# Gate maxima: first batch broadcast on TensorE with its mask, second batch through DRAM, new engine orders, last output block in halves

### What is the reference?

```python
# layer 1: 4 heads of 128
log_D = where(causal, cs[s] - cs[t], -inf) + igate[t]       # cs: cumulative sum of log sigmoid(f gate)
D = exp(log_D - max_log_D)                                   # max over t, one number for each row s
C = (q @ k.T / sqrt(dh)) * D
h = C / (max(abs(sum(C)), exp(-max_log_D)) + 1e-6) @ v
x = x + layernorm(h) * outnorm_scale
# layer 2: 8 heads of 64, four experts that see 512, 256, 128, 64 features of their 64 tokens
q, k, v = per-expert projections of layernorm(layernorm(x)) ;  a = softmax(q @ k.T * 512**-0.5) @ v
x = x + per-expert projection of a + layernorm(x)
```

### What does the change do?

Of pair 0 only batch 0 is spread by TensorE, head by head, and the causal mask is added in PSUM by a second matmul (identity times mask). ScalarE's exponential reads it from PSUM; VectorE's step sel0 is gone. Batch 1 of pair 0 takes the way of the other pairs: stored to DRAM, loaded back, masked on GpSimd. The selector is smaller and is built later in GpSimd's order, and VectorE's bias rows (bias) come earlier. The first output block (o.0) of each pair starts with the operands that are ready first. The second output block of the last pair is made in two halves in two banks, added and stored half by half. All five orders in PLAN are new.

```diff
     "tensor": """
-        0.warm.17 0.xt.0.0 0.xt.0.1 0.xt.1.0 0.xt.1.1 0.spare.2 1.xt.0.0 0.gate 1.xt.0.1 1.xt.1.0 0.gsum 1.xt.1.1 1.gate 0.sx.0.0 1.gsum 0.bc.0 0.cols
-        0.bc.1 0.sx.0.1 0.sx.0.2 0.sx.0.3 0.u.0.0 0.sx.1.0 0.u.0.1 0.sx.1.1 0.u.0.2 0.u.0.3 0.sx.1.2 0.u.1.0 0.sx.1.3 0.u.1.1 0.u.1.2 0.u.1.3 1.sx.0.0
-        2.xt.0.0 1.cols 2.xt.0.1 2.spare.14 2.xt.1.0 2.xt.1.1 2.gate 1.u.0.0 1.sx.0.1 2.gsum 1.sx.0.2 1.sx.0.3 1.sx.1.0 1.sx.1.1 1.sx.1.2 1.spare.2
+        0.warm.17 0.xt.0.0 0.xt.0.1 0.warm.4 0.xt.1.0 0.xt.1.1 1.xt.0.0 0.gate 1.xt.0.1 1.xt.1.0 0.gsum 1.xt.1.1 1.gate 0.sx.0.0 1.gsum 0.bc.0 0.cols
+        0.bc.1 0.sx.0.1 0.bc.2 0.sx.0.2 0.u.0.0 0.bc.3 0.sx.0.3 0.u.0.1 0.sx.1.0 0.u.0.2 0.sx.1.1 0.u.0.3 0.sx.1.2 0.u.1.0 0.sx.1.3 0.u.1.1 0.u.1.2
+        0.u.1.3 1.sx.0.0 2.xt.0.0 1.cols 2.xt.0.1 2.spare.14 2.xt.1.0 2.xt.1.1 2.gate 1.u.0.0 1.sx.0.1 1.sx.0.2 1.sx.0.3 1.sx.1.0 2.gsum 1.sx.1.1
...
     "vector": """
-        0.xs.0 0.xs.1 1.xs.0 0.gw 1.xs.1 2.xs.0 0.lsg 0.scan 2.xs.1 1.lsg 0.sel0.0.0 0.sel0.0.1 0.sx.0.0 0.sel0.1.0 0.sx.0.1 0.sx.0.2 1.scan 0.sx.0.3
+        0.xs.0 0.xs.1 1.xs.0 1.xs.1 0.bias 0.gw 2.xs.0 0.lsg 0.scan 2.xs.1 0.sx.0.0 0.sx.0.1 1.lsg 0.sx.0.2 1.scan 0.sx.0.3 0.sx.1.0 0.ustat.0.0
...
     "gpsimd": """
-        0.maxsel 0.xs.0 0.xs.1 1.xs.0 1.xq.0 1.xs.1 1.xq.1 2.xs.0 2.xs.1 2.xq.0 1.sel.0 2.xq.1 0.tail_a 1.sel.1 0.rs 0.xn.0 0.xn.1 3.xs.0 3.xq.0
+        0.xs.0 0.xs.1 1.xs.0 1.xq.0 1.xs.1 1.xq.1 0.maxsel 2.xs.0 2.xs.1 0.sel.1 2.xq.0 1.sel.0 2.xq.1 0.tail_a 1.sel.1 0.rs 0.xn.0 0.xn.1 2.sel.0
...
     "sync": """
-        0.ldx.0 0.ldx.1 1.ldx.0 1.ldx.1 0.gatec 0.vecs 0.ldkx.0 0.ldkx.1 1.ldkx.0 2.ldx.0 1.ldkx.1 0.ldw.0 2.ldx.1 0.ldxr 0.ldvx.0 1.ldxr 0.ldvx.1
-        1.ms 2.ldkx.0 1.mb.0 1.ldvx.0 2.ldkx.1 0.ldw.1 1.mb.1 1.ldvx.1 3.ldx.0 0.ldw.2 3.ldx.1 3.ldkx.0 2.ldvx.0 3.ldkx.1 2.ldvx.1 2.ms 2.mb.0 2.mb.1
+        0.ldx.0 0.ldx.1 1.ldx.0 0.vecs 1.ldx.1 0.ldkx.0 0.gatec 0.ldkx.1 1.ldkx.0 2.ldx.0 1.ldkx.1 0.ldvx.0 0.ldvx.1 2.ldx.1 0.ms 0.mb.1 0.ldxr 1.ms
+        0.ldw.0 1.mb.0 1.mb.1 2.ldkx.0 2.ldkx.1 1.ldvx.0 1.ldvx.1 1.ldxr 0.ldw.1 0.ldw.2 3.ldx.0 3.ldkx.0 2.ms 3.ldkx.1 2.mb.0 3.ldx.1 2.ldvx.0 2.mb.1
...
@@ Banks.free @@
                     if p == 0:
-                        self.eng.wait_ge(sel0_ready, h + 1)
+                        self.eng.wait_ge(dec_ready, h + 1)
...
@@ sync @@
             def st(p, k):
+                if k == 1 and p == PAIRS - 1:
+                    sp.wait_ge(half_added, 1)
+                    sp.dma_start(out_d[p, 0, 0:TE, :, 0:S], xr[p % 2][0:TE, 0:G:T, 0:S]).then_inc(stored[p % 2], 16)
+                    sp.wait_ge(o_added, 2 * p + k + 1)
+                    sp.dma_start(out_d[p, 0, 0:TE, :, S:D], xr[p % 2][0:TE, 0:G:T, S:D]).then_inc(stored[p % 2], 16)
+                    return
...
@@ vector @@
-            def sel0(p, b, k):
-
-                dve.wait_ge(bc_filled, b + 1)
-                rows = attn[b][:, k].rearrange("p (h q) -> p h q", h=2)
-                tile = mb[b][:, 2 * k:2 * k + 2]
-                dve.tensor_tensor(tile[:, :, 0:S], rows, max_mask.unsqueeze(1).broadcast_to([P, 2, S]), ALU.add)
-                dve.tensor_tensor(tile[:, :, S:3 * P], rows[:, :, P:S], max_mask[:, 0:P].unsqueeze(1).broadcast_to([P, 2, P]), ALU.add).then_inc(sel0_ready, 1)
...
@@ scalar, dec @@
-                if p == 0:
-                    act.wait_ge(sel0_ready, 2 * b + h // 2 + 1)
+                tile, col = mb[(PB * p + b) % NMB][:, h], b * NH + h
+                if p == 0 and b == 0:
+                    act.wait_ge(bc_filled, h + 1)
+                    rows = attn[h // 2][:, h % 2]
                 else:
-                    act.wait_ge(sel_ready, 2 * p - 1 + b)
...
-                act.activation(tile[:, 0:S], tile[:, 0:S], ACT.Exp, bias=g_col[p % 2][:, 0, col:col + 1], scale=-1.0)
...
+                    act.wait_ge(sel_ready, 2 * p + b)
+                    rows = tile
+                act.activation(tile[:, 0:S], rows[:, 0:S], ACT.Exp, bias=g_col[p % 2][:, 0, col:col + 1], scale=-1.0)
...
@@ tensor @@
-            def bc(p, b):
+            def bc(p, h):
                 pe.wait_ge(rows_ready, 1)
                 pe.wait_ge(max_sel_ready, 1)
-                for h in range(NH):
-                    ins = mm(attn[b][:, h // 2, (h % 2) * S:(h % 2 + 1) * S], max_sel[:, b * NH + h], g_rows[:], True, True)
-                ins.then_inc(bc_filled, 1)
+                dst = attn[h // 2][:, h % 2]
+                mm(dst[:, 0:S], max_sel[:, h], g_rows[:], True, False)
+                mm(dst[:, 0:P], ident[:], max_mask, False, True)
+
+                mm(dst[:, S:3 * P], max_sel[:, h], g_rows[:, P:S], True, False)
+                mm(dst[:, S:3 * P], ident[:], max_mask, False, True).then_inc(bc_filled, 1)
...
             def o(p, k):
...
                 if k == 0:
+                    mm(dst[:], ones_r[1][:], ob_r[:], True, False)
+                    pe.wait_ge(a_ready, 2 * p + 1)
+                    mm(dst[:, 0:S], a0[:, P:2 * P], wo[:, 0, 0:S], False, False)
                     for b in range(PB):
-                        late = dst[:, S + b * P:S + (b + 1) * P]
-                        ins = mm(late, a0[:, S + b * P:S + (b + 1) * P], wo[:, 0, 0:P], False, True)
+                        late = slice(S + b * P, S + (b + 1) * P)
+                        mm(dst[:, late], a0[:, late], wo[:, 0, 0:P], False, True)
+                    pe.wait_ge(a_ready, 2 * p + 2)
+                    full(mm(dst[:, 0:S], a1[:, P:2 * P], wo[:, 1, 0:S], False, True))
+                    return
+                inputs = [a0[:, 0:P], a1[:, 0:P], a23[:, 0], a23[:, 1]]
+
+                parts = [(dst, slice(0, D))]
+                if p == PAIRS - 1:
+                    parts = [(dst, slice(0, S)), (attn[0][:, 0], slice(S, D))]
+                    pe.wait_ge(exp_done, 4 * PAIRS)
+                for half, part in parts:
+                    mm(half[:, part], ones_r[0][:], ob_r[:, part], True, False)
+                    for c, tokens in enumerate(inputs):
+                        ins = mm(half[:, part], tokens, wo[:, c, part], False, c == C - 1)
+                    if part.stop < D:
+                        ins.then_inc(half_filled, 1)
                 full(ins)
```

More of the change, by code:

```diff
@@ new lines @@
+        3.sx.1.2 3.u.1.1 3.sx.1.3 3.u.1.2 2.k.0 3.u.1.3 2.q.0 2.k.1 2.s.0.0 4.cols 2.k.2 2.v.0 2.q.1 2.v.1 2.k.3 2.v.2 5.xt.0.0 2.s.0.1 5.xt.0.1
+        4.sx.0.0 2.v.3 2.s.1.0 2.s.1.1 3.nt.0 4.sx.0.1 3.nt.1 4.u.0.0 4.sx.0.2 4.u.0.1 3.q.0 3.k.0 3.q.1 5.xt.1.0 3.k.1 5.xt.1.1 2.pt.0.0 3.k.2
+        4.sx.0.3 2.pt.0.1 3.k.3 2.pt.0.2 3.s.0.0 5.gate 3.s.0.1 2.pt.0.3 4.u.0.2 2.pt.1.0 5.gsum 2.pt.1.1 4.sx.1.0 2.pt.1.2 4.u.0.3 2.pt.1.3 2.pv.0
+        3.s.1.0 2.pv.1 3.s.1.1 4.sx.1.1 2.o.0 5.cols 2.o.1 4.u.1.0 3.v.0 3.pt.0.0 4.u.1.1 3.v.1 4.sx.1.2 3.pt.0.1 4.sx.1.3 4.u.1.2 3.pt.0.2 4.u.1.3
@@ new lines @@
+        3.dec.0.0 3.dec.0.1 2.u.1.3 1.pt.0.1 1.v.1 1.v.2 1.pt.0.2 1.v.3 1.pt.0.3 4.xt.0.0 1.pt.1.0 4.xt.0.1 1.pt.1.1 4.xt.1.0 1.pt.1.2 1.pt.1.3
+        4.xt.1.1 3.dec.0.2 3.dec.0.3 3.dec.1.0 1.pv.0 4.gate 3.dec.1.1 1.pv.1 3.dec.1.2 3.u.0.0 4.gsum 3.dec.1.3 3.u.0.1 3.u.0.2 2.nt.0 3.u.0.3
+        3.u.1.0 2.nt.1 4.lsg 3.u.1.1 3.u.1.2 2.k.0 3.u.1.3 2.q.0 2.k.1 2.k.2 4.cols 2.v.0 2.s.0.0 2.v.1 2.q.1 2.k.3 2.v.2 4.dec.0.0 5.xt.0.0 4.dec.0.1
+        2.s.0.1 5.xt.0.1 2.v.3 3.nt.0 3.nt.1 4.u.0.0 2.s.1.0 4.dec.0.2 2.s.1.1 3.q.0 4.u.0.1 3.k.0 5.xt.1.0 3.q.1 5.xt.1.1 2.pt.0.0 3.k.1 3.k.2
@@ new lines @@
+        4.v.0 5.u.1.3 4.q.0 4.v.1 6.cols 4.k.1 6.dec.0.0 6.dec.0.1 4.s.0.0 7.xt.0.0 4.v.2 4.q.1 4.k.2 7.xt.0.1 4.v.3 6.dec.0.2 4.k.3 7.xt.1.0
+        6.dec.0.3 7.xt.1.1 6.u.0.0 4.s.0.1 5.nt.0 5.nt.1 4.pt.0.0 7.gate 4.s.1.0 4.s.1.1 6.dec.1.0 5.q.0 5.k.0 4.pt.0.1 5.q.1 5.k.1 4.pt.0.2 6.u.0.1
+        4.pt.0.3 7.gsum 5.k.2 4.pt.1.0 7.lsg 6.dec.1.1 5.k.3 4.pt.1.1 4.pt.1.2 5.s.0.0 6.u.0.2 4.pt.1.3 5.s.0.1 4.pv.0 4.pv.1 5.s.1.0 7.cols 6.dec.1.2
+        6.dec.1.3 5.s.1.1 7.dec.0.0 6.u.0.3 5.pt.0.0 7.dec.0.1 6.u.1.0 7.dec.0.2 5.v.0 5.v.1 7.dec.0.3 6.u.1.1 5.pt.0.1 6.u.1.2 5.pt.0.2 6.u.1.3
@@ new lines @@
+        0.sx.1.1 0.ustat.0.1 0.ustat.0.2 0.sx.1.2 0.ustat.0.3 0.sx.1.3 0.ustat.1.0 0.ustat.1.1 0.ustat.1.2 0.ustat.1.3 0.tail_a 0.cen.0 1.sx.0.0
+        0.cen.1 0.nrm.0 0.nrm.1 0.x1s.0 0.x1s.1 1.sx.0.1 1.sx.0.2 2.lsg 1.sx.0.3 1.sx.1.0 1.sx.1.1 1.ustat.0.0 1.sx.1.2 2.scan 1.sx.1.3 1.ustat.0.1
+        1.ustat.0.2 1.ustat.0.3 1.ustat.1.0 3.xs.0 1.ustat.1.1 1.ustat.1.2 1.ustat.1.3 1.tail_a 1.cen.0 1.cen.1 1.nrm.0 1.x1s.0 1.nrm.1 1.x1s.1
+        0.s.0.0 2.sx.0.0 0.s.0.1 0.pn.0.0 0.pn.0.1 2.sx.0.1 3.xs.1 0.s.1.0 2.sx.0.2 0.s.1.1 2.sx.0.3 0.pn.1.0 0.pn.1.1 2.sx.1.0 1.s.0.0 1.s.0.1 3.lsg
@@ new lines @@
+        2.pn.0.1 4.sx.0.0 4.sx.0.1 2.s.1.1 2.pn.1.0 4.sx.0.2 6.xs.0 4.ustat.0.0 4.sx.0.3 3.s.0.0 2.pn.1.1 5.lsg 4.sx.1.0 3.s.0.1 5.scan 3.s.1.0
+        3.pn.0.0 3.s.1.1 2.o.0 4.ustat.0.1 3.pn.0.1 4.sx.1.1 6.xs.1 3.pn.1.0 2.o.1 4.sx.1.2 4.ustat.0.2 4.sx.1.3 4.ustat.0.3 3.pn.1.1 4.ustat.1.0
```

(51 more changed lines are left out.)

154 lines of the change are left out of this document (62 added, 92 removed).

### What did one profiled run look like?

How to read it: one execution, slowest core, us unless ns; L and a number is a source line. 1 busy time by engine, 2 the same in 40 slices (tenths; PEclk the granted TensorE clock), 3 DMA queues, 4 the chain that set the end, 5 groups by cost and what they waited for, 6 DMA issues and landing times.

```text
span 459.1 us, 9208 instructions
## 1 busy us (share of the span) xinstructions
PE 438.7 (96%) x3046; PEld 333.3 (73%) x3046; DVE 291.4 (63%) x853; ACT 296.8 (65%) x805; POOL 230.0 (50%) x413
## 2 busy tenths in 40 slices
PE   5999989999999999999999989999999999999994
PEld 5678777588776597678776678678766878587562
DVE  6499998765459876752566987640377869522222
ACT  3655664788877453896678744786778643786940
POOL 7525557668254655376058196338154057842320
PEclk9899999999999999999999999999999999999999
DMA  7979853400275138400067268000038050000033
GB/s 263 351 240 288 289 159 109 156 14 22 75 233 180 46 127 261 165 2 0 13 201 249 93 178 269 14 1 0 1 109 258 3 166 19 3 1 0 1 92 93
DMA packets 48547, 54.46 MB, mean 119 GB/s; under 512 B 2235, under 2 KB 34035, under 8 KB 48500
## 3 DMA queue, kind: packets, MB, share of 16 engines
q1 hardware_dynamic: 48500, 53.87, 36.2%
HBM read 45.41 MB, written 8.45 MB: 117 GB/s over the span
## 4 chain that ended last, share of the span: by engine, by line
PE 64%; DVE 16%; POOL 8%; DMA 5%; issue 3%; ACT 1%; SPq 1%; DVEq 0%; POOLq 0%; ACTq 0%
PE gen L833 48%; PE attn L833 8%; DVE xr L646 5%; PE gen L993 5%; POOL xn L494 3%; DMA x_in<-in_x 2%; DVE stat L652 2%; DVE um L633 2%; DMA out<-xr 2%; POOL r L478 1%; POOL u_rs L469 1%; DVE stat L555 1%; PE gen L844 1%; DMA xr<-in_x 1%; DVE mb L592 1%
## 5 line engine op out<-in xcount | busy, mean ns | idle before, releaser
L513 POOL TENSOR_SCALAR prob<-prob,p_inv 128x256 f32<-128x256 f32 x128 | 59.0, 480 | 92.0 <-DVE p_inv L667 91.7
L799 ACT ACTIVATE prob<-attn,neg_max 128x256 f32<-128x256 f32 x128 | 59.0, 485 | 9.4 <-DVE neg_max L662 9.3
L662 DVE TENSOR_REDUCE neg_max<-attn 128x4 f32<-128x1024 f32 x32 | 38.8, 1217 | 37.4 <-PE attn L833 37.4
L833 PE MATMUL gen<-n,wk 128*128 128x256 f32 (+1 forms) x320 | 60.9, 338 | 0.2 <-ACT n L696 0.2
L833 PE MATMUL gen<-wv,n 128*128 128x512 f32 x128 | 60.3, 595 | 0.0
L592 DVE SCALAR_TENSOR_TENSOR mb<-gen,mb 128x384 f32<-128x384 f32 x56 | 30.7, 552 | 41.8 <-PE gen L833 36.4
L693 ACT ACTIVATE prob_t<-gen 128x512 f32<-128x512 f32 (+1 forms) x72 | 40.8, 580 | 19.7 <-PE gen L993 17.3
L833 PE MATMUL gen<-vx,mb 128*128 128x129 f32 x384 | 52.8, 276 | 0.7 <-DVE mb L592 0.7
L833 PEld LDWEIGHTS gen<-n,wk 128*128 128x128 f32 x320 | 49.0, 191 | 6.0 <-issue 1.4
L833 PEld LDWEIGHTS gen<-vx,mb 128*128 128x128 f32 x384 | 48.5, 192 | 6.4 <-issue 4.5
L833 PE MATMUL gen<-xq_t,kx_t 128*128 128x256 f32 x224 | 46.7, 333 | 0.9 <-DVE mb L592 0.9
(11 more groups left out here) (127 smaller groups left out, 823.5 us busy)
## 6 DMA issues: line engine op xcount, KB each, us to landing
kx_t<-in_ctx_t SPq DMA_DIRECT2D x16, 512.0 KB, 6.7
xr<-in_x SPq DMA_DIRECT2D x8, 1024.0 KB, 5.6
vx<-in_ctx SPq DMA_DIRECT2D x32, 256.0 KB, 5.2
x_in<-in_x SPq DMA_DIRECT2D x14, 512.0 KB, 3.9
mb<-m_rows SPq DMA_DIRECT2D x14, 512.0 KB, 4.8
out<-xr SPq DMA_DIRECT2D x8, 512.0 KB, 2.9
out<-xr SPq DMA_DIRECT2D x16, 256.0 KB, 3.7
xn<-in_x SPq DMA_DIRECT2D x2, 512.0 KB, 7.1
```

Of the source, the lines that this page charges most:

```text
L513: ins = pool.tensor_scalar(prob[:, b, s, u], prob[:, b, s, u], p_inv[:, b, j, u, i:i + 1], 1.0, ALU.mult, ALU.mult)
L662: dve.tensor_reduce(neg_max[:, b, j].rearrange("p u i -> p (u i)"), attn[n % 2][:].rearrange("p u (i k) -> p u i k", i=2), AX.X, ALU.max, ...
L799: ins = act.activation(prob[:, b, 2 * j + i, u], attn[n % 2][:, u, i * S:(i + 1) * S], ACT.Exp, bias=neg_max[:, b, j, u, i:i + 1], accum_o ...
L833: return pe.matmul(dst, lhs, rhs, start=first, stop=last, skip_group_check=True)
```

### What were the times without the change?

| | before |
|---|---|
| median of 3 runs | 461.47 us |
| the profiled execution's own time | 460.95 us |
| its span in the profile | 459.1 us |
| TensorE matmul busy | 438.7 us (96%), 3046 instructions |
| TensorE weight load busy | 333.3 us (73%) |
| VectorE busy | 291.4 us (63%) |
| ScalarE busy | 296.8 us (65%) |
| GpSimd busy | 230.0 us (50%) |

### What did the forecast say?

TensorE was taken to set the pace from about 26 us, leaving only some 20 us idle to win. Terms 1.2 + 1.2 - 0.5 - 0.4 + 1.0 + 0.5 + 1.9 = 4.9 us gave 456.5 us, range 452.5 to 461.0.

### Did it help?

New time over old: 1.0046, so close to no change.

| | before | after |
|---|---|---|
| median | 461.24 us (17 runs, 459.89 to 463.91) | 463.94 us (17 runs, 461.28 to 464.96) |
| ratio, 95% interval | | 1.0046 [1.0026, 1.0065] |
| the profiled execution's own time, its span | 460.95, 459.1 us | 462.73, 460.8 us |
| mean granted clock in that span | 0.996 | 0.995 |
| TensorE, VectorE, ScalarE, GpSimd busy in it | 438.7, 291.4, 296.8, 230.0 us | 440.2, 293.7, 297.6, 232.1 us |

The account below looks back on a forecast made before the run.

Parts of the forecast that it names:

- The reordered steps themselves I leave at zero.: Middle of the kernel: the changed orders of the steps were counted as neither gain nor loss, 0 us.
- The start: Start of the kernel, up to the first decays: gains of 1.2 and 1.2 us, less 0.5 and 0.4.
- the later selector: Start, GpSimd: building the broadcast's selector behind the second pair's scaling frees up to 1.7 us, counted as 1.2.
- the mask additions: Start, before the first decay: mask additions leave VectorE and TensorE's added mask costs less, a gain of 1.2 us.
- the longer broadcast: Start, TensorE: the broadcast has 2,560 columns for 2,048, a loss of 0.5 us.
- The masked rows of the second batch: Start, way through DRAM: masked rows at about 29 us, roughly when ScalarE finishes the first batch; minus 0.4 for the wait.
- case for the other side: Small store queues behind large loads, second batch's rows 4 us late, new orders open some 2 us of waits: about 462.5.
- The middle: TensorE's 5.6 us of waits for normalized rows: VectorE loses about 4.4 us of mask work, a gain of 1.0 us.
- The fillers: Middle, TensorE: dropped filler matmuls gain 0.5 us.
- The end: End of the kernel: earlier first output block, halved last addition and smaller last store, together a gain of 1.9 us.
- the earlier start of the last block: End, TensorE: the first output block begins before the last ScalarE copy, waited for 1.18 us; a gain of 1.0 us.
- the halved addition: End: the last addition of 1.38 us halves to 0.7, a gain of 0.7 us.

### Why was the prediction wrong?

The forecast was 456.5 us, 4.9 us less than before. Measured were 463.94 us for 461.24, ratio 1.0046 [1.0026, 1.0065].

**The main cause.** The new orders of the steps cost more than the new end of the kernel gains. With three places of these orders put right (the gate weights on VectorE ahead of the bias rows, two copies on ScalarE ahead of decays that need GpSimd's mask, and GpSimd's scalings of pairs 4 and 7 ahead of its part of pair 5's normalization) the changed kernel took 460.47 us where it took 463.6 as it was, on the same chip, 12 runs each, ratios to the kernel before 0.9989 [0.9974, 1.0005] and 1.0057 [1.0032, 1.0082]. That is 3.1 us. The new output step alone in the kernel before took 2.3 us off (458.7 for 460.98, ratio 0.9945 [0.9926, 0.9964], 4 runs). How the 3.1 us divide among the three places isn't settled: two of them undone alone gave 1.0035 and 1.0033 with wide intervals, the third no gain.

**The step that failed** is "The reordered steps themselves I leave at zero." The forecast priced what the diff adds and removes and took five hand-written orders as neutral. They decide which instruction an engine is held behind:

- VectorE's bias rows were taken to move to an idle stretch. It was idle, but the gate weights stood behind them, and behind the statistics of pair 1's second batch, whose rows arrived at 10.67 us; the weights came at 14.51 us instead of 10.46, and TensorE waited 1.78 us for them. With the weights ahead of the bias rows they came at 12.78, held by the load of the gate constants, which the new order of transfers had moved back: the bias rows were less than half of the delay.
- On ScalarE two copies that TensorE needs stood behind decays that need GpSimd's mask. At 55 us TensorE waited 1.86 us where it had waited 0.67 before; with the copies ahead it was 1.12.
- In pair 5, GpSimd's scalings ran beside VectorE's normalization, whose groups took 2.88 and 3.01 us for some 2.2. The normalized rows came 3.1 us later than before, part of it a lag from earlier pairs, and TensorE waited 2.03 us. With GpSimd's steps earlier the first group took 2.15 us again, the second still 3.01, and the wait was 0.98 us.

**The clock came on top of the waits.** About half of the 3.1 us goes with TensorE's granted clock: its mean over the runs rose from 0.9924 to 0.9959 when the three places were undone, 0.0035 x 461 = 1.6 us. That the other half is waiting is inferred. In the traces the clock fell to 1.2 GHz for 3.4 us during or within about 1 us after waits of 1.8 to 2.7 us, in a kernel whose TensorE is busy 96% of the time. Over 17 runs of the kernel after, the time rose by 0.9 us for each us of clock lost, so a fall of 3.4 us at half costs about 1.5 us (an estimate by a straight line). The Trainium skill, "TensorE: Matmul & The Clock Gate", section "Terms", puts the loss of throttled time at that time x (1 - K/N). By that rule, as an estimate, such a fall costs 1.7 us; the runs agree roughly. (K of N is the share of clock pulses that pass, here one half.) Single profiles scatter too much to show it: four executions of the kernel after and of close variants of it had spans of 458.5 us without a fall, 458.7 and 460.8 with one, and 462.8 with two. The forecast had no term for the clock at all.

**The start was sized well and counted wrongly.** 1.2 us for the later selector and 1.2 for the mask additions gave 2.4, and the first decay did come 2.4 us earlier (25.07 for 27.46). With 0.5 off for the longer broadcast and 0.4 for a wait the forecast had 1.5 us for the start. Only 0.66 us reached the end of that pair's products: TensorE's gate product was 0.3 us earlier (and that much only because in the profile of before the clock was at half just ahead of it), its one wait of 0.92 us in the stretch behind was gone, and the longer broadcast took some 0.6 back, about as forecast. An earlier start of a step is worth no more than what it saves the bounding engine in waits. The masked rows of the second batch were forecast at about 29 us and came at 29.40; this term was right. The forecast's case for the other side wanted two things at once: these rows 4 us late, which did not happen, and new orders that open waits of some 2 us, which did. Its 462.5 us is the nearest number of the forecast to the 463.94 measured, in part by luck, since one of its two conditions failed.

**The middle had the wrong sign.** 1.0 us was to be won from the waits for normalized rows, because VectorE has less mask work. They grew from 5.6 to 7.4 us in the profiles. The mask work did go, but VectorE's busy time rose from 291.4 to 293.7 us: the two kinds of instruction that center and scale the products, 128 each over all pairs, took 76.5 us for 72.5. Relief in one stage doesn't help a later one, where the same engine is held by its neighbour. Pair 0 shows both sides: VectorE's centering took 2.51 and 2.92 us for 2.19 and 2.18, the rows on GpSimd 1.89 and 2.20 us for 1.52 and 1.63, beside VectorE's scan for pair 2, and they came 1.76 us later than before. With that scan and one GpSimd scaling moved away, the rows took 1.6 us each and the centering 2.19 again, so the overlap makes these steps long; what that costs in the end isn't shown, for that kernel had new waits of its own (472.49 us).

**The fillers.** 0.5 us was counted for dropped filler matmuls (matmuls of the identity that nobody reads). None was dropped on balance: the kernel before has 17 + 2 + 14 + 2 of them and the kernel after 17 + 4 + 14, 35 each; two moved from 53 us to the start. At 53 us that takes some 0.4 us of matmul time away, but in front of a wait for VectorE that grew by 1.2. No run prices the term. With 24 more fillers the kernel took 467.78 us, as TensorE's idle time lay at other places there.

**The end was right.** 1.9 us forecast, 2.3 measured alone. In the profiles the parts are 1.26 us for the earlier start of the last block (1.0 forecast), 0.53 for the halved addition, less 0.1 (0.7), and 0.7 behind it, with the smaller last store (0.2).

**What stays open.** The kernel with the three places undone (0.9989) is still 0.44% or 2.0 us behind the output step alone (0.9945, 4 runs), on different chips. If the parts add up, the new broadcast, the way through DRAM and the rest of the orders cost 2.0 us where 3.0 us of gain was forecast for them. Pair 0's normalized rows, for which TensorE still waits 2.71 us there (1.85 before), are a likely place: TensorE went on 0.57 us later than before, with the clock at half, and was 1.6 us behind by the last product with the values. The late gate constants are another. No run isolates either. The new code under the old orders took 464.29 us, but with a wait of 3.4 us for a load that its own transfer order made, so it doesn't tell.

### What carries over to other kernels?

Where one engine is busy 96% of the time, price a change by the waits of that engine which it shortens or opens, not by when a step begins, and read each moved step for what stands behind it in its engine's order. A step that depends on a late transfer or on an engine with uncertain durations goes behind what the bounding engine is waiting for. Count, too, what is really gone: fillers that move are not fillers that are dropped. A new wait of 2 us on TensorE can cost 1.5 us more (the estimate above), for the clock may fall behind it, in some executions and not in others; so compare means of a dozen runs and their granted clock, not two profiles.

### What did the runs show of the hardware?

- A GpSimd select over 128 x 512 takes 0.64 us alone. Beside a row of VectorE's instructions with two inputs (24 of them, about 0.27 us each) the first of two took 6.38 us: it waited out the row, ended 0.5 us behind it, and both took 6.97. In the kernel before the same select began 2.1 us ahead of the end of such a row and took 2.61 us, again to 0.5 us behind it. In other executions, begun within 0.03 us of the same time, it went through at once, both in 1.50 us, and VectorE's group of eight took 2.92 us for 2.17. In nine profiles (of after and of the eight runs of kernels made from it) the long form came five times and the short one four times, and where both began near 45.6 us nothing in the order of the two engines told them apart. The Trainium skill, "SBUF — State Buffer", section "Who interferes with whom", calls the port pair that VectorE and GpSimd share an exclusive lock and says that a VectorE instruction with two SBUF inputs contends with a GpSimd instruction that reads SBUF. The traces agree: in the long form GpSimd stands still while VectorE keeps its 2.17 us. That the loser can be held over a whole row of the other's instructions, and not over one, is seen here.
- TensorE's clock fell in or after waits of 1.8 to 2.7 us, and equally didn't: after the 2.71 us wait at 62 us it fell in one execution of the changed kernel and stayed at 2.4 GHz in the other, and after the 1.86 us wait at 55 us it fell in a close variant and in neither of these two. Mean clock and median time on one chip: 0.9924 and 463.6 us for the changed kernel, 0.9952 and 462.3 with the copies first, 0.9959 and 460.47 with three places undone, 0.9957 and 460.9 before. The first stands apart in both; the other three differ little in clock and by 1.8 us in time, so the clock is not all of it.
- The statistics of pair 1's second batch, which wait for its rows to arrive, began between 10.67 and 11.94 us in six profiles of kernels with the same order there, and VectorE's first bias instruction behind them between 12.16 and 13.43. An in-order engine passes this spread on to whatever TensorE needs behind such a step: its wait for the gate weights ran from 1.78 to 3.08 us.
